# Graph layer kernel, edge loop: count stores moved to SyncE's queue, four PSUM copies moved to VectorE

**Trace summary.** The page is one execution under the profiler, slowest core; times in us unless marked ns, Lnnn a source line. Parts: engine busy times, 40 slices in busy tenths (PEclk is TensorE's granted clock), DMA queues, the critical chain, the costliest instruction groups (busy, mean ns, idle before and its releaser), DMA issues. The chain is left out here.

```text
span 3162.5 us, 75616 instructions
## 1 busy us (share of the span) xinstructions
PE 2268.9 (72%) x23929; PEld 1088.6 (34%) x23929; DVE 2593.6 (82%) x3596; ACT 2406.5 (76%) x3935; POOL 1574.4 (50%) x991
## 2 busy tenths in 40 slices
PE   4488888888888876666666666666666666666666
PEld 3376667667766751111111111111111111111111
DVE  5766666666666639999999999999999999999998
ACT  0377777777777758888878888888888888788887
POOL 2400000000000006777777777777777777677776
PEclk9799999999999989999999999999999999999999
DMA  5577777777777753332333233332333233233332
GB/s 157 150 271 260 248 266 251 253 252 263 256 246 253 261 189 88 85 87 82 88 84 88 84 86 84 85 87 84 87 89 86 84 85 87 80 87 87 87 85 58
DMA packets 325588, 450.07 MB, mean 142 GB/s; under 512 B 119217, under 2 KB 286969, under 8 KB 325331
## 3 DMA queue, kind: packets, MB, share of 16 engines
q1 hardware_dynamic: 265628, 282.06, 31.1%
q10 hardware_dynamic: 58903, 163.27, 13.9%
q0 software_dynamic: 800, 1.64, 0.2%
HBM read 268.78 MB, written 178.07 MB: 141 GB/s over the span
## 5 line engine op out<-in xcount | busy, mean ns | idle before, releaser
L1268 POOL TENSOR_TENSOR wa<-wa,counts 128x896 f32<-128x896 f32 x686 | 1430.6, 2085 | 529.3 <-ACT wa L1248 529.3
L1182 PE MATMUL sca<-qb,kb 32*128 32x448 f32 x2744 | 710.5, 594 | 630.7 <-DVE wa L1316 611.6
L1285 DVE SCALAR_TENSOR_TENSOR wb<-scb,counts 128x896 f32<-128x896 f32 x686 | 749.1, 1092 | 69.9 <-issue 4.8
L1244 ACT ACTIVATE scb<-scb 128x896 f32<-128x896 f32 x686 | 618.8, 902 | 161.1 <-DVE scb L1311 161.0
L1316 DVE TENSOR_SCALAR wa<-sca 128x896 f32<-128x896 f32 x686 | 740.9, 1080 | 0.0
L1182 PE MATMUL scb<-qb,kb 32*128 32x448 f32 x2744 | 710.6, 594 | 0.0
L1248 ACT ACTIVATE wa<-wa 128x896 f32<-128x896 f32 x686 | 653.0, 952 | 18.0
L1195 PE MATMUL acc<-wb,vb 128*32 128x448 f32 x2744 | 655.2, 556 | 2.5 <-POOL wa L1268 2.5
L1195 PE MATMUL acc<-wa,vb 128*32 128x448 f32 x2744 | 655.2, 556 | 0.0
L1182 PEld LDWEIGHTS sca<-qb,kb 32*128 32x128 f32 x2744 | 207.7, 185 | 1180.0 <-DVE wa L1316 1144.3
L1003 PE MATMUL acc<-hpart,slab 128*128 128x288 f16 x2401 | 505.9, 290 | 70.5 <-ACT rowsT L903 70.2
(11 more groups left out here) (158 smaller groups left out, 1934.9 us busy)
## 6 DMA issues: line engine op xcount, KB each, us to landing
counts<-count_d SPq DMA_DIRECT2D x686, 224.0 KB, 2.5
count_d<-rowsT ACTq DMA_DIRECT2D x294, 512.0 KB, 3.3
attr_w<-in_edge_attr SPq DMA_DIRECT2D x392, 240.0 KB, 3.9
keys_d<-srct SPq DMA_DIRECT2D x1, 6875.0 KB
dst_w<-dstf_d SPq DMA_DIRECT2D x196, 5.0 KB, 4.1
count_d<-rowsT ACTq DMA_DIRECT2D x49, 64.0 KB, 3.3
q_d<-qt SPq DMA_DIRECT2D x49, 64.0 KB, 2.7
qb<-q_d SPq DMA_DIRECT2D x14, 224.0 KB, 2.6
```

What stands on the lines that cost most here:

```text
L1182: last = pe.matmul(bank, kb[32 * q:32 * q + 32, t * P:(t + 1) * P], qb[32 * q:32 * q + 32, par, :], start=True, stop=True)
L1244: act.activation(scb[:, (par + t) % 2, :, 0:CW], scb[:, (par + t) % 2, :, 0:CW], ACT.Exp, scale=-1.0).then_inc(exp_b, 1)
L1268: pool.tensor_tensor(wa[:, r, :, :], wa[:, r, :, :], cnt[:, t % C, :].unsqueeze(1).to_broadcast([P, 2, CW]), ALU.mult).then_inc(w_a, 1)
L1285: dve.scalar_tensor_tensor(out=wb[:, ring(t), :, :], in0=scb[:, (par + t) % 2, :, 0:CW], scalar=REST_LO, in1=cnt[:, t % C, :].unsqueeze(1) ...
```

**Timings so far.**

| what | value |
|---|---|
| time, median of 3 runs | 3156.02 us (3154.86 to 3157.64) |
| profiled execution | 3164.36 us, span 3162.5 us |
| one step of the edge loop, 300 to 1100 us (38 steps) | 21.05 us |
| ScalarE in that stretch: copy to `rowsT` of 128x512 (x458) / copy to `slab` (x610) | 604 ns / 500 ns mean |
| ScalarE there: `kb`, `qt`, `vb` (x38 or x39 each) | 372, 380, 271 ns mean |
| ScalarE there: `sums` (x38) | 491 ns mean |
| VectorE there: 128x96 from PSUM to `x1` (x38) | 250 ns mean |
| DMA there, both queues: ScalarE's q10 / SyncE's q1 | 40.5% / 33.9% of 16 engines' time |
| time to landing there: a count store of 512 KB / an attribute load of 240 KB | 3.3 us / 3.9 us (median) |

**Reference program.**

```python
h = relu(layernorm(x))                        # layer 0: sum of messages, then an MLP
m = h[src] + edge_attr
aggr = segment_sum(m, dst, 6250)
x = x + (1 + eps) * h + relu(aggr @ W1 + b1) @ W2 + b2
h = relu(layernorm(x))                        # layer 1: attention over the edges, 4 heads of 24
q, k, v = (h[src] @ qW), (h[dst] @ kW), (h[dst] @ vW)
e = exp(clip(sum_over_head(q * k), -10, 10))
w = e / (segment_sum(e, src, 6250)[src] + 1e-8)
x = x + h + segment_sum(w * v, src, 6250)
```

**Modification.** The seven count stores of a tile are issued by SyncE, in a new order among its loads: second half of the attributes, node results, `xe`, stores 0 and 1, the next tile's first half of attributes and its destinations, then stores 2 to 6. SyncE waits for `tp_used` where ScalarE waited. `finish` (`acc` to `sums`) moves to VectorE, behind the second one-hot group of the next step. `node_qkv` (keys, queries, values from PSUM) moves to VectorE, behind its sixth group.

```diff
--- before.py
+++ after.py
@@ -549,28 +549,52 @@
                 sp.dma_start(q_d[:, at], qt[:, :]).then_inc(q_out, 16)
 
             with sp.If(fast == 1):
+                def firsts_of(b):
+                    return [sp.value_load(coarse_i[0:1, bass.ds(b * CPT + w, 1)], min_val=0, max_val=E - CWIN)
+                            for w in range(CPT)]
+
+                def load_attr(b, h, firsts):
+                    late(sp, attr_done[h], b)
+                    for w, first in enumerate(firsts):
+                        sp.dma_start(attr_w[:, h, w, :, :].rearrange("p k c -> p (k c)"),
+                                     attr[bass.ds(first, CWIN), :].rearrange("(h p k) c -> h p (k c)", h=2, k=CK)[h]
+                                     ).then_inc(attr_in[h], 16)
+
+                def load_first(b, par):
+                    firsts = firsts_of(b)
+                    late(sp, rel_ready, 2 * b - 2)
+                    load_attr(b, 0, firsts)
+                    for w, first in enumerate(firsts):
+                        sp.dma_start(dst_w[:, par, :, w, :],
+                                     dstf_d[bass.ds(first, CWIN)].rearrange("(h p k) -> p h k", h=2, k=CK)
+                                     ).then_inc(dst_in[par], 16)
+
+                def store_rows(st, at, store):
+
+                    last = min(2 * store + 1, NBATCH - 1)
+                    cols = slice(store * 8 * P, (tiles_of(last)[-1] + 1) * P)
+                    sp.wait_ge(tp_used, st * NBATCH + last + 1)
+                    sp.dma_start(count_rows[at, cols], rowsT[:, store % 4, 0:cols.stop - cols.start]
+                                 ).then_inc(rows_out[store % 4], 16)
+
                 def tile(b, par, windows, turns, node, attend):
+                    if turns:
+                        at = rows_of(sp, b - 1)
                     if windows:
-                        firsts = [sp.value_load(coarse_i[0:1, bass.ds(b * CPT + w, 1)], min_val=0, max_val=E - CWIN)
-                                  for w in range(CPT)]
-                        late(sp, rel_ready, 2 * b - 2)
-                        for h in range(2):
-                            if h == 1 and attend and not (isinstance(b, int) and b == 3):
-                                store_node(b - 4)
-                            late(sp, attr_done[h], b)
-                            for w, first in enumerate(firsts):
-                                sp.dma_start(attr_w[:, h, w, :, :].rearrange("p k c -> p (k c)"),
-                                             attr[bass.ds(first, CWIN), :].rearrange("(h p k) c -> h p (k c)", h=2, k=CK)[h]
-                                             ).then_inc(attr_in[h], 16)
-                            if h == 0:
-                                for w, first in enumerate(firsts):
-                                    sp.dma_start(dst_w[:, par, :, w, :],
-                                                 dstf_d[bass.ds(first, CWIN)].rearrange("(h p k) -> p h k", h=2, k=CK)
-                                                 ).then_inc(dst_in[par], 16)
+                        load_attr(b, 1, firsts_of(b))
+                    if attend and not (isinstance(b, int) and b == 3):
+                        store_node(b - 4)
                     if node:
                         load_xe(b - 2)
-                    if attend and not windows:
-                        store_node(b - 4)
+                    if turns:
+                        for store in range(2):
+                            store_rows(b - 1, at, store)
+                    if windows and not (isinstance(b, int) and b == NT - 1):
+                        load_first(b + 1, 1 - par)
+                    if turns:
+                        for store in range(2, NSTORE):
+                            store_rows(b - 1, at, store)
+                load_first(0, 0)
                 all_tiles(sp, tile)
                 store_node(NT - 1)
             with sp.Else():
@@ -733,7 +757,25 @@
                 dve.tensor_tensor(xh[:, :], x1[:, :], cen[:, :], ALU.add).then_inc(xh_s, 1)
                 dve.nop().then_inc(step_s, STEPS - n[0])
 
+            def node_qkv(j):
+                at = rows_of(dve, j)
+                dve.wait_ge(qkv_p, j + 1)
+                dve.tensor_scalar(kb[:, at], pn[:, 0, P:2 * P], spare[:, 1:2], None, ALU.add).then_inc(qkv_s, 1)
+                late(dve, q_out, 16 * j)
+                dve.tensor_scalar(qt[:, :], pn[:, 0, 0:P], spare[:, 0:1], None, ALU.add).then_inc(qkv_s, 1)
+                dve.tensor_copy(vb[:, bass.ds(j, 1), :, 0:DH],
+                                pn[:, 0, 2 * P:2 * P + D].rearrange("p (t h d) -> p t h d", t=1, h=HEADS)
+                                ).then_inc(qkv_s, 1)
+
             with dve.If(fast == 1):
+                def finish(st, par):
+
+                    dve.wait_ge(tp_ready, (st + 1) * NBATCH)
+
+                    late(dve, aggr_s, st)
+                    dve.tensor_copy(sums[:, :, :].rearrange("p a f -> p (a f)"), acc[:, par, 0:4 * D]
+                                    ).then_inc(rows_ready, 1)
+
                 def tile(b, par, windows, turns, node, attend):
                     for gi in range(NGT):
                         if windows:
@@ -761,8 +803,12 @@
                                 turn_weights()
                         if attend and gi == 0:
                             node_first(b - 3)
+                        if node and gi == 1:
+                            finish(b - 2, par)
                         if attend and gi == 2:
                             node_second(b - 3)
+                        if attend and gi == 5:
+                            node_qkv(b - 3)
                 all_tiles(dve, tile)
             with dve.Else():
                 turn_weights()
@@ -838,9 +884,11 @@
                 work(GTILES)
                 node_first(0)
                 node_second(0)
+                node_qkv(0)
                 with dve.Fori(1, NT) as j:
                     node_first(j)
                     node_second(j)
+                    node_qkv(j)
 
         @block.scalar
         def _(act):
@@ -878,16 +926,6 @@
                 act.wait_ge(h2T_p, j + 1)
                 act.activation(h2T[:, :], pn[0:D, 1, 0:P], ACT.Copy).then_inc(h2T_s, 1)
 
-            def node_qkv(j):
-                at = rows_of(act, j)
-                act.wait_ge(qkv_p, j + 1)
-                act.activation(kb[:, at], pn[:, 0, P:2 * P], ACT.Identity, bias=spare[:, 1:2]).then_inc(qkv_s, 1)
-                late(act, q_out, 16 * j)
-                act.activation(qt[:, :], pn[:, 0, 0:P], ACT.Identity, bias=spare[:, 0:1]).then_inc(qkv_s, 1)
-                act.activation(vb[:, bass.ds(j, 1), :, 0:DH],
-                               pn[:, 0, 2 * P:2 * P + D].rearrange("p (t h d) -> p t h d", t=1, h=HEADS),
-                               ACT.Copy).then_inc(qkv_s, 1)
-
             with act.If(fast == 1):
                 def rows(st, par, batch):
 
@@ -902,19 +940,6 @@
                     act.wait_ge(tp_ready, n + 1)
                     act.activation(rowsT[:, buf, half:half + len(tiles) * P], tp[:, (par + batch) % 2, 0:len(tiles) * P],
                                    ACT.Copy).then_inc(tp_used, 1)
-                    if batch % 2 == 1 or batch == NBATCH - 1:
-                        cols = slice(store * 8 * P, (4 * batch + len(tiles)) * P)
-                        act.wait_ge(tp_used, n + 1)
-                        act.dma_start(count_rows[bass.ds(st * P, P), cols], rowsT[:, buf, 0:cols.stop - cols.start]
-                                      ).then_inc(rows_out[buf], 16)
-
-                def finish(st, par):
-
-                    act.wait_ge(tp_ready, (st + 1) * NBATCH)
-
-                    late(act, aggr_s, st)
-                    act.activation(sums[:, :, :].rearrange("p a f -> p (a f)"), acc[:, par, 0:4 * D],
-                                   ACT.Copy).then_inc(rows_ready, 1)
 
                 def tile(b, par, windows, turns, node, attend):
                     weights_in(b)
@@ -928,14 +953,11 @@
                             rows(b - 1, 1 - par, batch_at(hg - 1))
                         if turns and hg == NH - 1:
                             rows(b - 1, 1 - par, NBATCH - 1)
-                            finish(b - 1, 1 - par)
                         if attend:
                             if hg == 2:
                                 node_std(b - 3)
                             elif hg == 7:
                                 node_h2T(b - 3)
-                            elif hg == 9:
-                                node_qkv(b - 3)
                         if node:
                             if hg == 11:
                                 node_aT(b - 2)
@@ -952,7 +974,6 @@
                     node_hidden(j)
                     node_std(j)
                     node_h2T(j)
-                    node_qkv(j)
                 node(0)
                 with act.Fori(1, NT) as j:
                     node(j)
```

**After the run.** The kernel now needs 8.7% more time.

The changed kernel takes 3434.45 us (median of 4, 3424.15 to 3439.0) against 3156.83 us before (3154.86 to 3160.58): a ratio of 1.0873, 95% interval 1.0846 to 1.0901. It is 278 us slower.

What follows compares the result with a forecast made beforehand. TensorE was taken as the edge loop's fullest engine, 17.7 of 21.05 us a step; shedding 1.0 + 1.0 us of its waits, about 2.0 to 2.1, over some 49 steps saves about 100 us: 3056 us, 3025 to 3105 (8 in 10).

Steps and rivals of the forecast that it cites:

- SyncE's stores come late only by a few us, and four rowsT buffers cover that: Edge loop, count stores moved to SyncE: issued only a few us later, with four rowsT buffers enough to absorb it.
- TensorE waits for none of them: Edge loop, copies moved to VectorE, about 1.3 us: TensorE never waits for them; sums are needed five half groups later.
- VectorE's 8 us of idle time a step: Edge loop: VectorE stands idle 8 us a step, out of which it takes over copies of about 1.3 us.
- The slab wait: Step's start: TensorE stands 1.19 us for slab copies held back by store and sums together; expected nearly gone.
- the gain that was forecast: Edge loop: 1.0 + 1.0 us of 21.05, about 2.0 to 2.1 a step, about 100 us over some 49 steps.
- rowsT wait: Edge loop: TensorE's wait for ScalarE's copies to rowsT, 1.5 us a step, expected cut to a third.
- The way to the other side: One in-order queue: waiting stores hold up attribute loads, or less dense service; 22.5 us a step, about 3225 us; slower: 0.09.

**Why the prediction was wrong.**

The forecast was 3056 us, about 100 us faster; the measured time is 3434.45 against 3156.83, 278 us slower.

**The main cause.** The change moves the count stores of ScalarE into SyncE's list and puts the store of a node's result `xh` behind them, behind four register reads and four attribute loads of the next step. `xh` has a single buffer, so VectorE, which works in order, waits 7.0 us a step for that store to land, and the one-hots behind it come 6.2 us late to TensorE, the fullest engine. With the node store alone put into the step that makes it, the kernel took 3164.85 us; with two buffers of `xh` and the store as late as ever, 3175.97 us; with the node store moved only ahead of the reads and loads of its own step, 3175.04 us. Each takes away one side of the same wait and brings back 258 to 270 of the 278 us.

**Where the forecast failed first: "SyncE's stores come late only by a few us, and four rowsT buffers cover that".** It looked at the transfers that were moved and at their buffers, and they do hold in the changed kernel: TensorE's wait for rowsT fell from 1.5 to 0.5 us a step. It did not look at the transfers that stay in SyncE's list. Before the change SyncE ran ahead of the work: it stood 8.7 us of each step in waits (331 of 800 us over 38 steps), 7.5 of them for TensorE to free an attribute buffer, and a node store went out 12 us before VectorE needed its buffer. With the count stores in the list SyncE waits for ScalarE's copies instead, 7.6 us a step, and everything behind them, the node store too, comes late; VectorE then waited 7.0 us a step for it.

**What held: the copies on VectorE, "TensorE waits for none of them".** With only the copies put back on ScalarE the kernel still took 3434.74 us, and with only the copies moved it took 3110.18 us against 3155.51, a gain. Their size was summed wrongly, at about 1.3 us where ScalarE's own durations add up to 1.5, and on VectorE they measured 1.5 (0.55, 0.35, 0.34 and 0.25); that changed nothing. What was missed on VectorE is another of its instructions, the write of `xh`: when it waits, the one-hots behind it wait too, and the kernel has two buffers of them. VectorE's 8 us of idle time a step do not help against that. The slab wait was put down to the store and the sums copy together; with the sums copy moved alone it only fell from 1.2 to 0.96 us a step, and most of it stayed until the stores moved too.

**The term that was missing: SyncE's own time.** With the late store mended there was still no gain (3164.85 against 3157.95). With the node store put into its own step, SyncE has 22 issues, 12.2 us, and two stretches of four register reads each, 7.3 us with what stands around them, in a step of 21.1 us, and waits for copies only 3.0 us in 800. The next tile's destinations come late from it, and TensorE waits 2.0 us a step for one-hots again. With one set of reads taken out, in the same order and the same queue, the step fell to 19.24 us and the kernel to 3083.45 us against 3155.51. So the gain that was forecast exists, at 72 us instead of 100 (the copies moved alone gave 45): TensorE's wait for the slab copies did go, its rowsT wait fell to about 0.7 us a step rather than the 0.5 forecast (28.2 us over some 40 steps), and about 0.8 of waiting for one-hots came in (31.3 over some 40).

**The way to the other side** was named as one queue for loads and stores, at about 3225 us. That an in-order list holds up what stands behind a waiting store was the right kind of thing, but the harm came to a node store and not to the attribute loads, and the queue's density was not it: in a gap of the changed kernel the one queue moved 335 GB/s at a DMA share of 0.98, and with one set of register reads less it moves 278 GB/s at 0.81 against 255 at 0.74 for the two before, 342 to 345 GB/s for a full share in all three. The times to landing do not decide it: at about the load of before (0.75), in the kernel with the node store early, count stores land later than before (4.1 us against 3.3) and attribute loads sooner (3.1 against 3.9). The Trainium skill, "DMA: Bandwidth & Descriptors", section "Issuing engines are not separate DMA queues", says that transfers run on the same 16 DMA engines whoever starts them, and that spreading them over engines saves only the sequencer's time for starting them, "which is usually small relative to the DMA itself". The trace agrees with the first half, as far as bytes per DMA share show it. The second half does not help here: one issue of 0.33 us is small beside the 2.6 us to landing of a count store, but 22 of them and eight register reads in one list filled the step.

**The clock, unforeseen.** TensorE stands idle for about 6 us in each step of the changed kernel, and in the 6 us behind such a gap the granted clock was 0.54 in the median of 29 gaps (0.50 to 0.78), mostly 1.2 of 2.4 GHz. Its busy time rose by 2.0 us a step. It is a consequence of the wait: with the node store early the granted clock of the loop is 0.97 (0.88 in the changed kernel), and 1.00 (300 to 700 us) where the register reads are halved too.

**What to carry to other kernels.**

Before moving a transfer into another engine's list, write down that list as it will stand, with its waits, issue times and register reads, and compare its sum with the step; then ask for every transfer behind the moved one who waits for it and how many buffers it has. An engine that only issues looks idle in a table of busy times, which does not count issues: its room is read from its waits. Nor is every wait room: SyncE waited 7.6 us a step for copies in the changed kernel, and that wait, with the reads and loads behind it, made the node store late. A second buffer of `xh` or an earlier place of its store in the list brought back 258 to 270 us here.

**What the runs showed of the hardware that was not expected.**

- Four window starts read into registers on SyncE took 2.6 us in the kernel before (585.4 to 588.0) and 2.9 and 3.7 us in the two stretches shown of the kernel with the early node store, with their arithmetic and range checks. The read itself (`TENSOR_LOAD` of one value in SBUF) took 0.27 us in the median, but 0.96 and 0.88 for the slowest of the four in these two stretches, both of which follow count stores. The Trainium skill, "DMA: Bandwidth & Descriptors", section "Latency and other measured facts", gives a floor of about 600 ns for a `tensor_load`, without saying from which memory; the shortest here, 0.26 us, is under it.
- In the kernel with the early node store, the store of `xh` took 0.92 us to issue (median of 36), and the store of q behind it 1.05, directly behind three count stores of 512 KB; in the changed kernel, where register reads and attribute loads stood between, both took 0.35. What lengthens the issue stays open: in the kernel with the node store first in its step, also directly behind count stores, the store of `xh` took 0.33 to 0.91 us and that of q 0.33.
- One queue in place of two moved as many bytes for the same DMA share: 278 GB/s at 0.81 and, for 6 us, 335 GB/s at 0.98, against 255 at 0.74 with two.
